# Two 256-token halves for the last FFN chunk, and denominators, normalisation and the sync engine's stores at later steps

**Profiler page.** How to read it: one execution, slowest core, us unless ns; L and a number is a source line. 1 busy time by engine, 2 the same in 40 slices (tenths; PEclk the granted TensorE clock), 3 DMA queues, 4 the chain that set the end, 5 groups by cost and what they waited for, 6 DMA issues and landing times.

```text
span 3792.8 us, 58159 instructions; the slowest of 8 cores (3775.5 to 3792.8 us)
## 1 busy us (share of the span) xinstructions
PE 3653.2 (96%) x18144; PEld 1761.4 (46%) x18144; DVE 1847.4 (49%) x2807; ACT 1178.8 (31%) x1563; POOL 1087.5 (29%) x1098
## 2 busy tenths in 40 slices
PE   5999999999999999999999999999999999999995
PEld 2448864444444444444434444444444444444442
DVE  0364567775677767777660111223221236566344
ACT  0003321110677777777760000111111011211100
POOL 2100000000333333333333333333333333333334
PEclk9999999999999999999999999999999999999997
DMA  9757986563456555556336444587873357677444
GB/s 161 122 106 199 231 232 174 158 177 98 84 102 121 100 111 115 111 105 115 124 106 248 154 165 144 176 247 224 233 229 119 111 170 238 208 236 234 150 156 136
DMA packets 256844, 609.92 MB, mean 161 GB/s; under 512 B 43296, under 2 KB 96544, under 8 KB 230688
## 3 DMA queue, kind: packets, MB, share of 16 engines
q1 hardware_dynamic: 178928, 410.34, 35.2%
q0 software_dynamic: 25344, 100.67, 17.6%
q10 hardware_dynamic: 52272, 95.18, 7.1%
HBM read 547.37 MB, written 192.94 MB: 195 GB/s over the span
## 4 chain that ended last, share of the span: by engine, by line
PE 80%; DMA 7%; DVE 4%; ACT 3%; issue 3%; POOL 2%; SPq 0%; ACTq 0%; DVEq 0%; POOLq 0%
PE ps_s L538 12%; PE ps_p L538 12%; PE ps_s L459 12%; PE ps_p L459 11%; PE ps_p L350 10%; PE ps_s L350 8%; DMA xtb<-xt 2%; DMA str<-wf_s 2%; PE ps_pv L350 2%; PE ps_den L350 2%; PE ps_pv L439 1%; PE ps_s L412 1%; PE ps_s L413 1%; PE ps_pv L441 1%; PE ps_s L345 1%
## 5 line engine op out<-in xcount | busy, mean ns | idle before, releaser
L350 PE MATMUL ps_p<-xtb,str 128*128 128x512 bf16 x2432 | 633.4, 380 | 0.0
L538 PE MATMUL ps_p<-yb,sgb 128*128 128x512 bf16 x2048 | 447.9, 379 | 0.0
L538 PE MATMUL ps_s<-yb,sgb 128*128 128x512 bf16 x2048 | 447.2, 379 | 0.0
L764 ACT ACTIVATE pr<-ps_s 128x1024 bf16<-128x1024 f32 x384 | 389.7, 1022 | 153.5 <-PE ps_s L413 130.9
L350 PE MATMUL ps_s<-xtb,str 128*128 128x512 bf16 x1472 | 328.9, 382 | 38.5 <-DMA xtb<-xt 38.5
L350 PEld LDWEIGHTS ps_p<-xtb,str 128*128 128x128 bf16 x2432 | 233.4, 98 | 255.7 <-issue 4.3
L1134 POOL TENSOR_TENSOR s<-s,z 128x512 f32<-128x512 f32 x124 | 157.6, 1271 | 558.6 <-DVE z L688 558.6
L538 PEld LDWEIGHTS ps_p<-yb,sgb 128*128 128x128 fp8e4 x2048 | 200.3, 98 | 243.0 <-issue 2.3
L538 PEld LDWEIGHTS ps_s<-yb,sgb 128*128 128x128 fp8e4 x2048 | 200.4, 98 | 241.6
L1117 POOL TENSOR_TENSOR s<-s,zt 128x512 f32<-128x512 f32 x124 | 157.5, 1270 | 539.8 <-DVE zt L670 539.8
L1077 POOL TENSOR_SCALAR_AFFINE_SELECT pr<-pr 128x512 bf16<-128x512 bf16 x256 | 176.3, 689 | 461.9 <-ACT pr L760 460.2
(11 more groups left out here) (140 smaller groups left out, 5133.6 us busy)
## 6 DMA issues: line engine op xcount, KB each, us to landing
wob<-wo_scr SPq DMA_DIRECT2D x32, 2048.0 KB, 9.7
sgb<-sg_scr SPq DMA_DIRECT2D x64, 1024.0 KB, 5.2
wvb<-wf_s SPq DMA_DIRECT2D x40, 1024.0 KB, 7.6
str<-wq_s POOLq DMA_DIRECT2D x32, 1024.0 KB, 11.1
wo_scr<-wo_s POOLq DMA_DIRECT2D x64, 512.0 KB, 7.2
zt<-xt SPq DMA_DIRECT2D x128, 256.0 KB, 7.5
z_scr<-zt ACTq DMA_DIRECT2D x128, 256.0 KB, 5.1
zl<-z_scr SPq DMA_DIRECT2D x128, 256.0 KB, 6.9
```

The source lines that it names most:

```text
L350: mm = te.matmul(bank(BANK[n]), strip(slot)[:, c * 128:(c + 1) * 128], XT[st // 2][:, c * 1024 + (st % 2) * 512:c * 1024 + (st % 2 + 1) * ...
L538: mm = te.matmul(bank(RING[t % 4]), SG[(t // 2) % 3][:, c * 256 + (o % 2) * 128:c * 256 + (o % 2) * 128 + 128], Y[:, (q % 2) * 16384 + c * ...
L764: sc.activation(pr[:], ps[:], AF.Exp, scale=ISCALE).then_inc(exp_out, 1)
```

**Timings so far.**

| what | value |
|---|---|
| time, median of 3 runs | 3796.84 us (3793.24 to 3800.81) |
| profiled execution, its own time | 3794.65 us |
| its span (slowest core, core 7) | 3792.8 us |
| spans of the 8 cores | 3775.5 to 3792.8 us |
| TensorE busy | 3653.2 us (96%) |
| VectorE, ScalarE, GpSimd busy | 1847.4, 1178.8, 1087.5 us |
| TensorE busy from 1200 to 2000 us (within attention) | 766.66 of 800 us |
| TensorE busy from 2000 to 3740 us | 1740.00 of 1740 us |
| TensorE busy from 3740 us to the end | 6.00 of 53 us |
| sync engine's queue waiting for GpSimd ahead of the store of an attention tile, 1000 to 2050 us | 471.0 us |
| DMA rate in three slices of 7.3 us after the last product | 304, 312, 286 GB/s, at least nine tenths busy in the first two |

**Reference program.**

```python
def reference(x, wq, wk, wv, wo, ffn_w, ffn_scale):        # x: 8 x 2048 x 4096, f32
    q, k = rope(x @ wq.T), rope(x @ wk.T)                  # 32 query heads, 8 key/value heads of 128
    v = x @ wv.T
    p = softmax(causal(q @ k.T / sqrt(128)))
    x = layernorm(x + (p @ v) @ wo.T)
    row_scale = clip(mean(abs(ffn_w), axis=1), 1e-8, None)
    out = (x @ sign(ffn_w / row_scale[:, None]).T) * row_scale * ffn_scale
    return layernorm(x + nan_to_num(out, nan=0.0, posinf=1e6, neginf=-1e6))
```

**Change tried.** FFN tiles are listed in `FT` as (chunk, output block, first column, width): three chunks of 512 tokens as before, then the last chunk as two passes of 256. The second pass takes the output blocks in reversed pairs and uses the four sign strips still held; there are four strip buffers instead of three. The statistics have nine entries instead of eight, and the normalisation after all products covers 256 tokens. In attention the denominator product, reciprocal and normalisation come one step later; the sync engine stores attention tiles three steps later and spilled projection tiles two steps later.

```diff
+FT = [(q, o, 0, 512) for q in range(3) for o in range(32)]
+FT += [(3, o, 0, 256) for o in range(32)]
+FT += [(3, 2 * (15 - i) + k, 256, 256) for i in range(16) for k in range(2)]
+SG_LOADS = [m for m in range(80) if not 64 <= m < 68]
+SG_PAIR = [FT[2 * m][1] // 2 for m in range(80)]
+SG_SLOT = [p % 4 for p in SG_PAIR]
...
-STAT_D = {0: (2,), 32: (3,), 64: (4, 5), 96: (6,)}
+STAT_D = {0: (2,), 32: (3,), 64: (4, 5), 96: (6,), 128: (7,)}
+PARTS = [(0, 0, 512), (1, 0, 512), (2, 0, 512), (3, 0, 256), (3, 256, 256)]
...
-for _q in range(3):
+for _q in range(4):
     for _o in range(32):
         NORM_AT.setdefault(32 * (_q + 1) + 2 + _o * 15 // 16, []).append((_q, _o))
...
-            SG = [pa(nc.sbuf_tensor(f"sgb{j}", [128, IC * 256], FP8)) for j in range(3)]
+            SG = [pa(nc.sbuf_tensor(f"sgb{j}", [128, IC * 256], FP8)) for j in range(4)]
...
-                if p - 3 in END_AT:
-                    denominators(END_AT[p - 3])
+                if p - 4 in END_AT:
+                    denominators(END_AT[p - 4])
...
-            for t in range(128):
-                q, o = t // 32, t % 32
+            for t, (q, o, c0, w) in enumerate(FT):
...
-                te.wait_ge(ld_sg[(t // 2) % 3], 16 * (t // 6 + 1))
+                m = t // 2
+                te.wait_ge(ld_sg[SG_SLOT[m]], 16 * SG_COUNT[m])
...
-                    mm = te.matmul(bank(RING[t % 4]),
+                    mm = te.matmul(bank(RING[t % 4])[:, 0:w],
...
-                                   Y[:, (q % 2) * 16384 + c * 512:(q % 2) * 16384 + (c + 1) * 512],
+                                   Y[:, (q % 2) * 16384 + c * 512 + c0:(q % 2) * 16384 + c * 512 + c0 + w],
...
             for k, o in enumerate(TAIL_V):
-                z2 = Z2[(96 + o) % NZ2]
-                ve.tensor_tensor(z2[:], z2[:], mean_of(7), op=ALU.subtract).then_inc(nrm_ta, 1)
+                ve.tensor_tensor(z2_part(4, o), z2_part(4, o), mean_of(8), op=ALU.subtract).then_inc(nrm_ta, 1)
...
-                if p - 4 in END_AT:
-                    inverse(END_AT[p - 4])
+                if p - 5 in END_AT:
+                    inverse(END_AT[p - 5])
...
-            for p in range(NP + 8):
-                if p in SPILL_AT:
-                    spill(SPILL_AT[p])
-                if p - 6 in END_AT:
-                    g = END_AT[p - 6]
+            for p in range(NP + 10):
+                if p - 2 in SPILL_AT:
+                    spill(SPILL_AT[p - 2])
+                if p - 9 in END_AT:
+                    g = END_AT[p - 9]
                     sy.wait_ge(at_out, g + 1)
...
-                sy.dma_start(out=ZT[t % 4][:], in_=d_z[o][:, q * 512:(q + 1) * 512]).then_inc(ld_z[t % 4], 16)
-                k = t // 2 + 2
...
-                    sy.dma_start(out=SG[k % 3][:], in_=d_sg[k % 16]).then_inc(ld_sg[k % 3], 16)
+                sy.dma_start(out=ZT[t % 4][:, 0:w], in_=d_z[o][:, q * 512 + c0:q * 512 + c0 + w]
+                             ).then_inc(ld_z[t % 4], 16)
+                m = t // 2 + 3
...
+                elif t % 2 == 0 and m in SG_LOADS:
+                    sy.wait_ge(ff_mm, t)
+                    sy.dma_start(out=SG[SG_SLOT[m]][:], in_=d_sg[SG_PAIR[m]]).then_inc(ld_sg[SG_SLOT[m]], 16)
...
-                if p - 5 in END_AT:
-                    normalise(END_AT[p - 5])
+                if p - 6 in END_AT:
+                    normalise(END_AT[p - 6])
```

More of the change, by code:

```diff
@@ L91 @@
 SPAN = 605
-MM_TO = [min(NM, (NM * (p + 1)) // SPAN) for p in range(NP + 3)]
+MM_TO = [min(NM, (NM * (p + 1)) // SPAN) for p in range(NP + 4)]
 DONE_AT = {}
@@ L128 @@
 NZ2 = 37
-STATS = [(0, (2, 3)), (1, (4, 5)), (0, (2, 3)), (0, (4, 5)), (1, (2, 3)), (0, (4, 5)), (0, (4, 5)), (0, (4, 5))]
+FT = [(q, o, 0, 512) for q in range(3) for o in range(32)]
+FT += [(3, o, 0, 256) for o in range(32)]
+FT += [(3, 2 * (15 - i) + k, 256, 256) for i in range(16) for k in range(2)]
+NFT = len(FT)
+SG_LOADS = [m for m in range(80) if not 64 <= m < 68]
+SG_PAIR = [FT[2 * m][1] // 2 for m in range(80)]
+SG_SLOT = [p % 4 for p in SG_PAIR]
+SG_COUNT = [sum(SG_SLOT[k] == SG_SLOT[m] for k in SG_LOADS if k <= m) for m in range(80)]
+STATS = [(0, 512, (2, 3)), (512, 512, (4, 5)), (0, 512, (2, 3)), (0, 512, (4, 5)), (512, 512, (2, 3)),
+         (0, 512, (4, 5)), (0, 512, (4, 5)), (0, 256, (2, 3)), (256, 256, (4, 5))]
 STAT_C = {64: (0, 1)}
-STAT_D = {0: (2,), 32: (3,), 64: (4, 5), 96: (6,)}
+STAT_D = {0: (2,), 32: (3,), 64: (4, 5), 96: (6,), 128: (7,)}
 FIRST = (0, 1, 2, 4)
-SECOND = (3, 5, 6, 7)
+SECOND = (3, 5, 6, 7, 8)
+PARTS = [(0, 0, 512), (1, 0, 512), (2, 0, 512), (3, 0, 256), (3, 256, 256)]
 PIECES = [(n // 2, n % 2) for n in range(64)] + [(o, q) for q in (2, 3) for o in range(32)]
@@ L151, with z2_slot @@
 TAIL_V = [o for o in range(32) if o % 3 != 1]
+def z2_slot(t):
+    q, o, c0, w = FT[t]
+    return (32 * q + o) % NZ2
 def build_nc():
@@ L194, in build_nc @@
     ld_zl = ring("ld_zl", 4)
-    ld_sg = ring("ld_sg", 3)
+    ld_sg = ring("ld_sg", 4)
     st_rope, st_rob = ring("st_rope", 3), ring("st_rob", 2)
@@ L203, in build_nc @@
     st_out = ring("st_out", NZ2)
+    st_half = sem("st_half")
     consts, proj_mm, rope_a, rope_b, rope_out = (sem("consts"), sem("proj_mm"), sem("rope_a"),
@@ L309, in mean_of, with z2_part, sum_columns @@
     def mean_of(j):
-        return bank(STATS[j][1][0])
+        return bank(STATS[j][2][0])[:, 0:STATS[j][1]]
     def rstd_of(j):
-        return bank(STATS[j][1][1])
+        return bank(STATS[j][2][1])[:, 0:STATS[j][1]]
+    def z2_part(part, o):
+        q, c0, w = PARTS[part]
+        return Z2[(32 * q + o) % NZ2][:, c0:c0 + w]
+    def sum_columns(t):
+        q, o, c0, w = FT[t]
+        return S1[:, c0:c0 + w], S2[:, c0:c0 + w]
     with nc.Block() as block:
@@ L464, in wo_part @@
                     mm.then_inc(wo_mm, 1)
-            for p in range(NP + 3):
+            for p in range(NP + 4):
                 if p < NP:
@@ L489, in _ @@
                     products(p - 2)
-                if p - 3 in END_AT:
-                    denominators(END_AT[p - 3])
+                if p - 4 in END_AT:
+                    denominators(END_AT[p - 4])
             def statistics(j):
-                ch = STATS[j][0]
+                c0, w = STATS[j][0:2]
                 if j < 2:
@@ L507, in statistics @@
                     te.wait_ge(acc2_out, 32 * (q + 1))
-                    if q >= 1:
-                        te.wait_ge(nrm_b, 32 * q)
-                    else:
-                        te.wait_ge(y_out, 64)
-                te.matmul(mean_of(j), ONED[:], S1[:, ch * 512:(ch + 1) * 512], start=True,
+                    if q == 0:
+                        te.wait_ge(y_out, 64)
+                    elif q == 3:
+                        te.wait_ge(y_out, 128)
+                    else:
+                        te.wait_ge(nrm_b, 32 * min(q, 3))
+                te.matmul(mean_of(j), ONED[:], S1[:, c0:c0 + w], start=True,
                           stop=True).then_inc(stat_mm, 1)
-                te.matmul(rstd_of(j), ONED[:], S2[:, ch * 512:(ch + 1) * 512], start=True,
+                te.matmul(rstd_of(j), ONED[:], S2[:, c0:c0 + w], start=True,
                           stop=True).then_inc(stat_mm, 1)
@@ L534, in _ @@
                     te.wait_ge(z_out, 125 + t)
-                te.wait_ge(ld_sg[(t // 2) % 3], 16 * (t // 6 + 1))
+                m = t // 2
+                te.wait_ge(ld_sg[SG_SLOT[m]], 16 * SG_COUNT[m])
                 te.wait_ge(yb_out, 32 * max(2, q + 1))
                 for c in range(IC):
-                    mm = te.matmul(bank(RING[t % 4]),
-                                   SG[(t // 2) % 3][:, c * 256 + (o % 2) * 128:c * 256 + (o % 2) * 128 + 128],
-                                   Y[:, (q % 2) * 16384 + c * 512:(q % 2) * 16384 + (c + 1) * 512],
+                    mm = te.matmul(bank(RING[t % 4])[:, 0:w],
+                                   SG[SG_SLOT[m]][:, c * 256 + (o % 2) * 128:c * 256 + (o % 2) * 128 + 128],
+                                   Y[:, (q % 2) * 16384 + c * 512 + c0:(q % 2) * 16384 + c * 512 + c0 + w],
                                    start=(c == 0), stop=(c == IC - 1))
@@ L544, in _ @@
                     statistics(j)
-            statistics(7)
+            statistics(8)
         @block.vector
@@ L651, in variance @@
                 ve.wait_ge(stat_t, j + 1)
-                ve.scalar_tensor_tensor(VAR[:], rstd_of(j), 1.0, VAR[:], op0=ALU.mult,
+                ve.scalar_tensor_tensor(VAR[:, 0:STATS[j][1]], rstd_of(j), 1.0, VAR[:, 0:STATS[j][1]], op0=ALU.mult,
                                         op1=ALU.subtract).then_inc(stat_v, 1)
@@ L677, in _ @@
             ve.wait_ge(cs_out, 1)
-            for t in range(128):
-                q, o = t // 32, t % 32
-                z2 = Z2[t % NZ2]
+            for t, (q, o, c0, w) in enumerate(FT):
+                k = z2_slot(t)
+                z2 = Z2[k][:, c0:c0 + w]
                 ve.wait_ge(ff_mm, t + 1)
-                if t >= NZ2:
```

(119 more changed lines are left out.)

**Forecast.** TensorE was taken to bound the kernel, 3653.2 of 3792.8 us. From 3796.8 us, attention -18, the end -14 and the last chunk +9 gave 3774 us, range 3755 to 3792.

**After the run.** Change in run time: -0.97%.

| | before | after |
|---|---|---|
| time, undisturbed runs | 3793.2 to 3805.7 us | 3758.5, 3763.7, 3763.8 us |
| ratio after/before (95% interval) | | 0.9903 (0.9888 to 0.9918) |
| profiled execution: its time, span of its slowest core | 3794.65, 3792.8 us (core 7) | 3763.77, 3762.2 us (core 4) |
| span, mean of the 8 cores | 3786.0 us | 3750.9 us |
| TensorE busy, core 7 of both | 3653.2 us | 3641.6 us |

The kernel became about 37 us faster. In some executions of every kernel here the cores of one die, or of both, ran at a lower clock, three of the six after (with them the median is 3979 us); all ratios leave those out.

The account below looks back on a forecast made before the run.

Parts of the forecast that it names:

- three sums: The prediction's totals: attention -18 us, the end -14 us, the last chunk +9 us.
- Denominator product a step later: Attention: the product one step later finds VectorE's sum of exponentials ready; 12 us back of 15.7 us waited.
- Query loads on time: Attention: with later normalisation and stores, waits for reloaded queries behind the sync engine's stores mostly end; 6 of 13.5 us.
- The end: After the last FFN product: work on 256 instead of 512 columns saves 16 us, less 2 us for packets; -14 us.
- the time that does not shrink with the columns: The end: fixed costs per instruction, taken as 0.1 us, in the estimates of 8 us and 16 us.
- packets of 1 KB: Stores at the end: packets of 1 KB instead of 2 may take back 2 us.
- The last chunk: FFN's last chunk in two halves: 6 us more for 256-column products plus 3 us allowed for loads and waiting; +9 us.
- contention and a sum to wait for: Last chunk, first half: strip loads beside stores, about 267 GB/s, and a 4.5 us sum inside a shorter tile; 3 us.
- the way to a slower kernel: Last chunk: strip loads and stores crowd DMA, TensorE stands 1.5 us in 32 tiles, 48 us, about 3822 us; slower 0.09.
- The attention sum of -18 us: Attention: 12 us from the denominator product and 6 us from query loads.

**Why the prediction was right, and where its terms were not.**

The forecast was 3774 us (3755 to 3792), 23 us less, with a chance of 0.80 for faster; the runs lie at 3758 to 3764 us, 37 us less, 0.9903 of before. That is inside the range, near its lower end: each of its three sums (attention, end, last chunk) had the right sign, and each was too pessimistic. The main cause is attention, and in it the denominator product that no longer stops TensorE, 22.6 us less on one core. Attention became 22.2 us shorter in the mean of the cores (1017.4 to 995.2), the end after the last product 16.6 us shorter (50.9 to 34.3), and the FFN between them 4.7 us longer. With the attention part alone the kernel took 0.9934 of the time before, with the FFN part alone 0.9971; the product, 0.9905, is the whole within the intervals.

- **Denominator product a step later, expected 12 us.** Right in mechanism and too small. The wait read from the trace, 15.7 us, was not its cost: a 512-column matmul counts 0.38 us as busy while the next can start after 0.216 us, so up to 0.16 us of every stop is hidden. From start to start the stops cost 24.2 us on one core, in 73 places rather than 32, and 1.6 us afterwards. No run moved this product without the reciprocal and the normalisation. The Trainium skill, "TensorE: Matmul & The Clock Gate", section "Single matmul latency", gives (398 + N)/2.4 ns for one warm matmul of N columns; worked out for 512 columns that is 379 ns, an estimate that the trace agrees with (379 ns is its median).
- **What the step missed on both sides.** The shift also ended GpSimd's delay of the causal selection: stops at those value products went from 12.4 to 2.4 us on one core. With the sync engine's shift alone the wait shown stayed at 7.2 us; with denominator product, reciprocal and normalisation moved and the sync engine as before it was 0.8 us. That it is the normalisation among the three is read from the trace: before, the selection stood behind it on GpSimd (1.27 us), mostly with the 0.6 us issue of a weight copy in between. Against it stands a new wait of 17.5 us (4.1 to 21.6): the reciprocal of a two-step group now sits on ScalarE one exponential ahead of the copy of the next group's sums, and the first value product of the group after waits for that copy. With this reciprocal one step later, attention fell by another 12.3 us.
- **Query loads on time, expected 6 us of the 13.5.** The 6 us did not show. The 13.5 us were those of the core that waited most. In the mean of the cores two executions of the old attention (the kernel before, and the one with the FFN part alone) waited 8.9 and 11.6 us for queries, two of the new (the whole change, and the attention part alone) 7.1 and 9.1 us: about 2 us less, no more than executions of one program differ. The stops at all score products fell more, from 25.1 to 14.7 us on one core, since less was also lost there to late exponentials and to products at the lower clock. The price of leaving the sync engine alone showed in an experiment: with only the denominator product, reciprocal and normalisation moved, TensorE waited 17.2 us for queries in the mean and up to 34.8 us on one core, with the stores moved too 9.1 us. The kernel took 0.9981 and 0.9934 of the time before. So the stores' shift was worth more as a protection of the other edits than by itself, where 0.9985 can't be told from no change.
- **The end, expected -14 us.** Measured -16.6. To the first normalisation 7.4 us instead of 11.6 (the forecast: 8 instead of 12.3), normalisation 18.1 instead of 29.7 (the forecast: 16 instead of 27.8, which stopped short of the last instruction), last stores and closing 8.6 instead of 9.2. So two steps were off against each other: normalisation was 2 us dearer than forecast, as the time that does not shrink with the columns is 0.17 us an instruction on VectorE and 0.23 us on GpSimd (estimates from 1.39 and 0.86, 2.64 and 1.55 us for the two instructions of a tile), not 0.1 us; and the 2 us allowed for packets of 1 KB did not show. During the normalisation after the change the DMA engines were 63% busy at 210 GB/s; before, 84% at 269 GB/s. (Of the three slices after the last product before the change, the one at 304 GB/s was nine tenths busy and the one at 312 GB/s eight tenths, not both nine.)
- **The last chunk, expected +9 us (6 for the products, 3 for contention and a sum to wait for).** Of the terms of the total this is the one most mis-sized: +4.7 us. A 256-column product takes 109.2 ns here (64 in 6.99 us), not 111 ns. The forecast divided a group's busy time by its count, and busy time holds the drain of the last product of each run; from start to start the value projection's products are 109.2 ns apart too. So 2048 of them cost 2.3 us more than 1024 at 216.1 ns, not 6. The Trainium skill, "TensorE: Matmul & The Clock Gate", section "Wait — 56ns, not 53.3ns?", states N/2.4 + 2.5 ns from start to start of warm matmuls; the estimate for 256 columns by it is 109.2 ns, and the trace agrees. The rest is one more pair of statistics products, 0.9 us, and a stop of 1.4 us: the sum of the third chunk is now waited for inside a tile half as long, as the forecast allowed for. Contention did not come, and neither did the way to a slower kernel. From 3520 to 3630 us, most of it in the first half (3500 to 3615 us), the DMA engines of the slowest core were 71% busy at 227 GB/s, not 267, the median strip landed after 7.4 us, and TensorE was busy throughout:

```profile
3520.00:3630.00 110.00, 110.00 (x1006) 98.39 (x1005) 67.67 (x126) 14.09 (x34) 43.95 (x64) 1.00 0.71 227
```

(Columns: stretch, its length, busy us and count of TensorE, weight loads, VectorE, ScalarE, GpSimd, granted clock, DMA share, GB/s.)

The attention sum of -18 us came near -22.2 by luck as much as by reading: two unforeseen effects, 10 us for and 17.5 us against, partly made up for an underrated main term.

**What to carry to other kernels.**

Measure stops of a pipelined engine from start to start: the idle time that a profile shows leaves out what the drain of the last instruction covers, and many short stops can cost half as much again as shown. When a dependent step moves later, list what then stands ahead of it in each in-order engine's program, the queue that issues DMAs included: here moving the normalisation without the stores behind it raised the waits for queries from 8.9 to 17.2 us, and a reciprocal ahead of a copy cost 17.5 us. Where the last chunk's post-processing can't overlap, halving the chunk shortens it, here from 50.9 to 34.3 us, at the price of a few us of extra work. A wait read on the slowest core of one execution may be the highest of eight: read the other cores before it is put into a sum.

**What the runs showed of the hardware.**

- A stop for a late query load also lowered the clock. The kernel before, core 7, has stops of 4.3 us that end at 1347.1 us and of 6.3 us that end at 1881.8 us (stretch, its length, busy us and count of TensorE, weight loads, VectorE, ScalarE, GpSimd, granted clock, DMA share, GB/s):

```profile
1330.00:1340.00 10.00, 10.00 (x54) 4.88 (x53) 8.30 (x16) 6.81 (x9) 4.43 (x6) 1.00 0.43 78
1340.00:1350.00 10.00, 5.73 (x22) 2.13 (x21) 5.66 (x9) 5.27 (x9) 4.36 (x5) 0.75 0.96 232
1350.00:1360.00 10.00, 10.00 (x47) 4.57 (x46) 5.14 (x10) 6.54 (x9) 1.86 (x3) 0.91 0.24 53
1870.00:1880.00 10.00, 5.45 (x30) 2.65 (x28) 7.30 (x14) 3.91 (x6) 2.48 (x4) 0.87 1.05 385
1880.00:1890.00 10.00, 8.25 (x28) 3.43 (x29) 1.27 (x3) 4.14 (x6) 0.00 (x0) 0.62 0.07 23
```

  The granted clock is 1.00 ahead of the first stop, 0.75 and 0.91 around and behind it, a mixture of 2.4 and 1.2 GHz: the first 512-column products behind the stop start 0.38 to 0.42 us apart instead of 0.216. In attention on core 7 such products cost about 5 us before and about 3 us after, counted in the table of stops; that part of the gain is the clock.
- With 256 columns weight loads of 98 ns still hid behind products of 109.2 ns: 64 products with a weight load each took 6.99 us from start to start.
- Halving the columns halved TensorE's time almost exactly (216.1 to 109.2 ns), but not the other engines': a normalisation instruction went from 0.69 to 0.42 us on VectorE and from 1.27 to 0.72 us on GpSimd.
